# The ends of two attentions: where the zero fills stand, how the norm scales are made, when the last output products begin

### Which function is being tuned?

```python
x = layernorm(x + ssm(x))                       # the scan
x = layernorm(x + cross_attention(x, context))  # 16 heads of 128, 8 key heads, no causal mask
h = x + self_attention(rmsnorm(x, norm1_w))     # 16 heads of 128, 4 key heads, rope, causal
x = layernorm(h + moe(rmsnorm(h, norm2_w)))     # top 2 of 8 experts

def layernorm(x): return (x - mean(x)) / sqrt(var(x) + 1e-5)
def rmsnorm(x, w): return x * rsqrt(mean(x * x) + 1e-5) * w
```

### What does the change do?

The 14 zero fills move from the end of the cross attention's SyncE program to the start of the self attention's, behind its first weight load. In the cross attention's end the second norm's scale, until now a power of a value made from the first power's result, becomes one power of var(1 + eps) + eps squared, made for four rows at once in the first half; VectorE centres the rows and multiplies by the weight, and ScalarE applies the scales (`norm_rows`, `norm_x`). In both attentions the last output projection is cut by heads: `first_parts` runs the products of the heads that are ready ahead of the last value product, into four PSUM banks (one of them the tail of the last scores bank), and `last_output` adds the rest behind it.

```diff
@@ buffers
+        acc = [psS[-1][:, NB * 512 - 512:NB * 512], psJ[1], psJ[0], psJ[2]]
-            wide_bank = [psS[i][:, k * 512:(k + 1) * 512] for i in range(2) for k in range(2)]
+            wide_bank = [psS[i][:, k * 512:(k + 1) * 512] for i in range(2) for k in range(2)][0:3]
@@ SyncE
             load_wo(0)
+            for dst, src, arrived in clear:
+                sp.dma_start(dst, src).then_inc(arrived, 16)
...
                 for i in range(NT):
                     sp.wait_ge(ln_done, i + 1)
                     sp.dma_start(keep[:, i, :], X[:, i, :]).then_inc(kept, 16)
-                for dst, src, arrived in clear:
-                    sp.dma_start(dst, src).then_inc(arrived, 16)
                 sp.wait_ge(kept, 16 * NT)
@@ GpSimd (waits left out)
-                for i in range(NT):
-                    nc.gpsimd.tensor_scalar(ve[:, row], mv[:, i, 1:2], EPS, 1.0, ALU.add, ALU.mult).then_inc(ve_done, 1)
-                    nc.gpsimd.tensor_tensor(rstd[:, row], ve[:, row], half_power[:], ALU.pow).then_inc(rstd_done, 1)
-                    nc.gpsimd.tensor_scalar(ms[:, row], mv[:, i, 1:2], rstd[:, row], rstd[:, row], ALU.mult,
-                                            ALU.mult).then_inc(ms_done, 1)
-                    nc.gpsimd.tensor_scalar(me[:, row], ms[:, row], EPS, 1.0, ALU.add, ALU.mult).then_inc(me_done, 1)
-                    nc.gpsimd.tensor_tensor(rr[:, row], me[:, row], half_power[:], ALU.pow).then_inc(rr_done, 1)
+                def both_scales(n, a, e):
+                    nc.gpsimd.tensor_scalar(me[:, a:e], mv[:, a:e, 1], 1.0 + EPS, EPS * EPS, ALU.mult,
+                                            ALU.add).then_inc(me_done, 1)
+                    nc.gpsimd.tensor_tensor(rr[:, a:e], me[:, a:e], half_power[:, 0:e - a], ALU.pow).then_inc(rr_done, 1)
...
+                both_scales(0, 0, 4)
+                own_scale(0, 0, 4)
...
@@ TensorE
+            def last_output(t, gs):
+                for g in gs:
+                    for q, (ho, hw) in enumerate(PAIRS):
+                        last = nc.tensor.matmul(acc[t][:, :], OT[1][:, ho, g, t * P:(t + 1) * P], WO[:, hw, g, :],
+                                                start=(g + q == 0), stop=(g == groups - 1 and q == 2))
...
+            early = list(range(groups - 2 if causal else groups - 1))
+            def first_parts():
...
+                pe.wait_ge(o_lo, h * groups + len(early))
+                pe.wait_ge(masked, (h + 1) * NS)
+                for t in range(TPB):
+                    if t:
+                        pe.wait_ge(job_free, jobs_before(h) + t + 1)
+                    last_output(t, early)
...
+                    if last and j == NS + TAIL - 1 - TPB:
+                        first_parts()
...
-            for t in range(TPB):
-                h = 2 * kv_heads - 1
-                output(h, 1, t, jobs_before(h) + JO + t, psJ[(1, 0, 2, 1)[t]])
+            if causal:
+                pe.wait_ge(o_lo, o_all - 1)
+                last_output(0, [groups - 2])
+                last_output(1, [groups - 2])
+                pe.wait_ge(o_lo, o_all)
+                last_output(0, [groups - 1])
+                for t in range(1, TPB):
+                    if t + 1 < TPB:
+                        last_output(t + 1, [groups - 2])
+                    last_output(t, [groups - 1])
+            else:
+                for i in range(3):
+                    norm_pe(pe, i)
+                pe.wait_ge(o_lo, o_all)
+                last_output(0, [groups - 1])
+                norm_pe(pe, 3)
+                for t in range(1, TPB):
+                    last_output(t, [groups - 1])
@@ ScalarE: norm_rows scales the centred rows, norm_x writes the normed rows
+                nc.scalar.activation(xw[i % 4], xw[i % 4], ACT.Identity, scale=rr[:, i:i + 1]).then_inc(xw_done, 1)
...
+                nc.scalar.activation(X[:, i, :], X[:, i, :], ACT.Identity, bias=shift[:, i:i + 1],
+                                     scale=rstd[:, i:i + 1]).then_inc(ln_done, 1)
@@ VectorE: norm_apply's two passes become one
-                nc.vector.tensor_scalar(X[:, i, :], X[:, i, :], mv[:, i, 0:1], rstd[:, i:i + 1], ALU.subtract,
-                                        ALU.mult).then_inc(ln_done, 1)
...
-                nc.vector.scalar_tensor_tensor(out=xw[i % 4], in0=X[:, i, :], scalar=rr[:, i:i + 1], in1=wb[:],
-                                               op0=ALU.mult, op1=ALU.mult).then_inc(xw_done, 1)
+                nc.vector.scalar_tensor_tensor(out=xw[i % 4], in0=X[:, i, :], scalar=mv[:, i, 0:1], in1=wb[:],
+                                               op0=ALU.subtract, op1=ALU.mult).then_inc(centred, 1)
@@ the calls
-                          tail=(norm1_w, X2, own_weights, own_loads, cleared))
+                          tail=(norm1_w, X2, own_weights, own_loads))
...
-                      lambda b, t: causal[:, S - (t + 1) * P:S], None, (ropeC, ropeS), ready=True)
+                      lambda b, t: causal[:, S - (t + 1) * P:S], None, (ropeC, ropeS), ready=True, clear=cleared)
```

More of the change, by code:

```diff
@@ L699, in head_loads, with attention @@
              Wv[:, bass.ds(kv * HD, HD)].rearrange("(k p) c -> p k c", p=P))]
-def attention(nc, name, X, XT, KVT, identF, weights, Wq, Wk, Wv, Wo, kv_heads, groups, keys, mask_of, flag, rope, ready=False, tail=None):
+def attention(nc, name, X, XT, KVT, identF, weights, Wq, Wk, Wv, Wo, kv_heads, groups, keys, mask_of, flag, rope, ready=False, tail=None, clear=()):
     NS = groups * TPB
@@ L811, in attention @@
         if tail is not None:
-            norm_w, keep, (WNraw, WN, next_in), next_loads, clear = tail
+            norm_w, keep, (WNraw, WN, next_in), next_loads = tail
             wb = sb("wb", [P, D], F32)
             stats, mv = sb("stats", [P, NT, 6], F32), sb("mv", [P, NT, 2], F32)
-            half_power = sb("half_power", [P, 1], F32)
-            ve, rstd, ms, me, rr = (sb(n, [P, NT], F32) for n in ("ve", "rstd", "ms", "me", "rr"))
+            half_power = sb("half_power", [P, TPB], F32)
+            ve, rstd, negm, shift, me, rr = (sb(n, [P, NT], F32) for n in ("ve", "rstd", "negm", "shift", "me", "rr"))
             xw = [SC[i][:, k * D:(k + 1) * D] for i in range(2) for k in range(2)]
-            wide_bank = [psS[i][:, k * 512:(k + 1) * 512] for i in range(2) for k in range(2)]
+            wide_bank = [psS[i][:, k * 512:(k + 1) * 512] for i in range(2) for k in range(2)][0:3]
             half_done, wb_in, stats_done, mv_done, ve_done, rstd_done, ln_done = (
                 s("half_done"), s("wb_in"), s("stats_done"), s("mv_done"), s("ve_done"), s("rstd_done"), s("ln_done"))
-            ms_done, me_done, rr_done, xw_done, kept, next_hi, next_lo = (
-                s("ms_done"), s("me_done"), s("rr_done"), s("xw_done"), s("kept"), s("next_hi"), s("next_lo"))
+            negm_done, shift_done, me_done, rr_done, centred, xw_done, kept, next_hi, next_lo = (
+                s("negm_done"), s("shift_done"), s("me_done"), s("rr_done"), s("centred"), s("xw_done"), s("kept"),
+                s("next_hi"), s("next_lo"))
+            rr_after = (1, 1, 1, 1, 2, 3, 4, 5)
+            shift_after = (1, 1, 1, 1, 2, 2, 3, 3)
             as4 = lambda ap: ap[:, :].rearrange("p (k t) -> p k t", k=DC)
@@ L985, in _ @@
                 pool.wait_ge(half_done, 1)
-                for i in range(NT):
-                    row = slice(i, i + 1)
-                    pool.wait_ge(mv_done, i + 1)
-                    nc.gpsimd.tensor_scalar(ve[:, row], mv[:, i, 1:2], EPS, 1.0, ALU.add, ALU.mult).then_inc(ve_done, 1)
-                    pool.wait_ge(ve_done, i + 1)
-                    nc.gpsimd.tensor_tensor(rstd[:, row], ve[:, row], half_power[:], ALU.pow).then_inc(rstd_done, 1)
-                    pool.wait_ge(rstd_done, i + 1)
-                    nc.gpsimd.tensor_scalar(ms[:, row], mv[:, i, 1:2], rstd[:, row], rstd[:, row], ALU.mult,
-                                            ALU.mult).then_inc(ms_done, 1)
-                    pool.wait_ge(ms_done, i + 1)
-                    nc.gpsimd.tensor_scalar(me[:, row], ms[:, row], EPS, 1.0, ALU.add, ALU.mult).then_inc(me_done, 1)
-                    pool.wait_ge(me_done, i + 1)
-                    nc.gpsimd.tensor_tensor(rr[:, row], me[:, row], half_power[:], ALU.pow).then_inc(rr_done, 1)
+                def both_scales(n, a, e):
+                    pool.wait_ge(mv_done, e)
+                    nc.gpsimd.tensor_scalar(me[:, a:e], mv[:, a:e, 1], 1.0 + EPS, EPS * EPS, ALU.mult,
+                                            ALU.add).then_inc(me_done, 1)
+                    pool.wait_ge(me_done, n + 1)
+                    nc.gpsimd.tensor_tensor(rr[:, a:e], me[:, a:e], half_power[:, 0:e - a], ALU.pow).then_inc(rr_done, 1)
@@ new lines, in own_scale @@
+                def own_scale(n, a, e):
+                    nc.gpsimd.tensor_scalar(ve[:, a:e], mv[:, a:e, 1], EPS, 1.0, ALU.add, ALU.mult).then_inc(ve_done, 1)
```

(97 more changed lines are left out.)

### What does the profiler show before the change?

The page is one execution under the profiler, slowest core; times in us unless marked ns, Lnnn a source line. Parts: engine busy times, 40 slices in busy tenths (PEclk is TensorE's granted clock), DMA queues, the critical chain, the costliest instruction groups (busy, mean ns, idle before and its releaser), DMA issues. The chain is left out here.

```text
span 1542.7 us, 25207 instructions
## 1 busy us (share of the span) xinstructions
PE 1378.4 (89%) x8067; PEld 736.4 (48%) x8067; DVE 1048.5 (68%) x1978; ACT 807.4 (52%) x1446; POOL 391.5 (25%) x599
## 2 busy tenths in 40 slices
PE   7989999999999999984879999987489999999971
PEld 4444444444444444431445555543256666666640
DVE  5857777777777777774678878784675565555554
ACT  5446666666666666640375656573254444344420
POOL 5402020111111111142574736450560000000124
PEclk9999999999999999986999999998689999999986
DMA  8236767676767576866335334353437345355334
GB/s 240 49 75 118 150 112 154 106 154 113 147 113 149 109 154 111 179 128 223 61 69 131 73 96 98 71 98 61 171 131 272 130 175 186 147 201 200 99 87 126
DMA packets 422077, 203.16 MB, mean 132 GB/s; under 512 B 369360, under 2 KB 383696, under 8 KB 422000
## 3 DMA queue, kind: packets, MB, share of 16 engines
q1 hardware_dynamic: 418224, 191.75, 51.3%
q0 software_dynamic: 3200, 10.49, 2.2%
q10 hardware_dynamic: 576, 0.00, 0.0%
HBM read 90.33 MB, written 18.55 MB: 71 GB/s over the span
## 5 line engine op out<-in xcount | busy, mean ns | idle before, releaser
L1266 DVE SCALAR_TENSOR_TENSOR X<-xa_SC,xa_rs,X 128x1024 f16<-128x1024 f32 x128 | 164.4, 1284 | 98.5 <-issue 97.8
L1146 ACT ACTIVATE X<-xa_SC,xa_rs 128x1024 f16<-128x1024 f32 x128 | 147.1, 1149 | 110.8 <-POOL xa_rs L959 110.8
L1044 PE MATMUL xa_psS<-xa_KT,xa_QT 128*128 128x512 f16 x768 | 186.4, 379 | 6.2 <-DVE xa_mn L1303 4.8
L1056 PE MATMUL xa_psO<-xa_PT,xa_V 128*128 128x512 f16 x768 | 173.4, 383 | 10.4 <-DMA xa_PT<-X 10.4
L959 POOL TENSOR_SCALAR xa_rs<-xa_rc,flag 128x1 f32<-128x1 f32 x128 | 34.2, 267 | 516.7 <-DVE xa_rc L1259 516.7
L1303 DVE CUSTOM_DVE_ANT_0 xa_SC<-xa_psS,maskb 128x1024 f32<-128x1024 f32 x128 | 154.9, 1210 | 4.5 <-PE xa_psS L1044 2.4
L1168 ACT ACTIVATE xa_SC<-xa_SC,xa_mn 128x1024 f32<-128x1024 f32 x128 | 145.5, 1136 | 13.4 <-DVE xa_mn L1303 13.3
L1677 PE MATMUL rmoe_psU<-rmoe_XGT,W 128*128 128x352 f16 x768 | 127.0, 314 | 6.4 <-issue 6.4
L1677 PE MATMUL rmoe_psG<-rmoe_XGT,W 128*128 128x352 f16 x768 | 126.7, 315 | 2.9 <-DVE rmoe_XGT L1760 1.5
L1782 DVE TENSOR_TENSOR rmoe_HF<-rmoe_psU,rmoe_SG 128x352 f32<-128x352 f32 x64 | 33.6, 524 | 137.5 <-ACT rmoe_SG L1734 133.7
L1692 PE MATMUL rmoe_psY<-W,rmoe_HT 128*128 128x512 f16 (+1 forms) x576 | 126.8, 379 | 0.0
(11 more groups left out here) (240 smaller groups left out, 2388.7 us busy)
## 6 DMA issues: line engine op xcount, KB each, us to landing
W13raw<-in_L_ffn_w_dram SPq DMA_DIRECT2D x16, 2048.0 KB, 12.2
W2raw<-in_L_ffn_w_dram SPq DMA_DIRECT2D x8, 2048.0 KB, 8.3
expert_rows_dram<-zeros SPq DMA_DIRECT2D x11, 512.0 KB, 5.2
xa_WPraw<-in_L_xattn_Wq_dram SPq DMA_DIRECT2D x8, 512.0 KB, 4.7
xa_WOraw<-in_L_xattn_Wo_dram SPq DMA_DIRECT2D x8, 512.0 KB
sa_WPraw<-in_L_ffn_wq_dram SPq DMA_DIRECT2D x4, 1024.0 KB, 7.6
sa_WOraw<-in_L_ffn_wo_dram SPq DMA_DIRECT2D x4, 1024.0 KB
expert_out_dram<-X SPq DMA_DIRECT2D x16, 256.0 KB, 2.0
```

The lines of the kernel that those rows point to most:

```text
L1044: last = nc.tensor.matmul(psS[j % NSC][:, c:c + cw], QT[b][:, hq, g, t * P:(t + 1) * P], KT[b][:, hk, c:c + cw], start=(q == 0), stop=(q = ...
L1056: last = nc.tensor.matmul(psO[:, c:], V[b][:, hv, blk, :], PT[g % NPT][:, blk, hp, c:], start=(blk + q == 0), stop=(blk == NBLK - 1 and q ...
L1146: nc.scalar.activation(PN[j % NPN][:, 0:w // P, 0, :], by_block(SC[j % NSC], w), ACT.Identity, scale=rs[:, j % 4:j % 4 + 1]).then_inc(norm ...
L1266: nc.vector.scalar_tensor_tensor(out=PN[j % NPN][:, 0:w // P, 1, :], in0=by_block(SC[j % NSC], w), scalar=rs[:, j % 4:j % 4 + 1], in1=PN[j ...
```

### How fast was the old version?

| | us |
|---|---|
| Time, median of 3 runs | 1536.17 |
| The profiled execution's own time | 1544.87 |
| Span of its profile | 1542.7 |
| TensorE matmul busy | 1378.4 (89%) |
| VectorE busy | 1048.5 (68%) |
| ScalarE busy | 807.4 (52%) |
| GpSimd busy | 391.5 (25%) |

### What happened to the run time?

Faster: a run takes 1.3% less time than it did.

The changed kernel takes 1515.81 us (the median of 4 runs, 1513.04 to 1517.19) against 1536.11 for the kernel before (4 runs): 20.3 us less between the medians, a ratio of 0.9873 with a 95% interval of 0.9853 to 0.9893, which is 16.4 to 22.6 us.

A forecast was written before the change was run, and what follows sets the result against it. The prediction took two block ends as the bound: SyncE's zero fills in the cross attention's, a serial TensorE chain in the self attention's. 12 + 9 + 2 = 23 us less gave 1513 us, range 1505 to 1523.

The forecast's parts named there:

- The zero fills: Cross attention's end: with SyncE's fills behind the barrier, the self attention's start moves from 724.1 to about 712, 12 us.
- The norm rows: Cross attention's end: one VectorE pass less per tile and earlier output products save about 2 us; the store may take it back.
- The self attention's end: Its serial chain shortens by 9 us: 7.6 from output products moved into TensorE's idle time, 1.5 from a faster value product.
- One or two us more from a shorter idle ahead of the self attention: Start of the self attention: a shorter TensorE idle before it may give 1 to 2 us more.
- The way to the other side: Self attention's first transposes: fills ahead in the same queue land late over the first heads, giving back 25 us: 1538 us.

### Why was the prediction right, and what it mis-sized?

The measured time lies inside the range, 2.8 us above the point, and the main cause is the one forecast. SyncE's 14 zero fills held the barrier at the cross attention's end: without them there, the next block's first product came 13.2 us earlier. And the self attention's last output products stood in a chain behind the last value product: with half of them ahead of it, that end took 9.7 us less in the profiles.

*The zero fills: 12 us forecast.* Right, and the largest part. With the fills' move alone the kernel took 1518.63 us, 15.0 less than before, and the time from the end of the cross attention's last value product to the self attention's first product fell from 33.6 to 20.4 us. With all of the change except this move that stretch took 36.7 us and the time was 1528.67.

*The norm rows: 2 us earlier, which the store of the normed rows (a DMA copy from `X` to `X2`) may take back, so counted as nothing.* The mechanism was right, but the store took back more than was gained. Counted from the last value product's end, the last split came 1.9 us earlier (19.64 to 17.76 us), as forecast. But the normed rows are now written by ScalarE behind its casts and scalings, the last store issue ends 18.9 us after that product instead of 15.9 with the fills alone moved, and the block ends with the store's landing. The sum is 1.4 us lost: 21.9 against 20.4. Writing the last two rows one cast earlier gave those back (20.4), although the last split then came 0.4 later. So in no run did the new norm scales, the moved row passes and the early products of this end together shorten the block; they were not run apart from each other.

*The self attention's end: 9 us forecast, 7.6 by moved work and 1.5 by the clock.* 9.7 were measured in the profiles, and this part alone brought the kernel to 1523.01, 10.6 less than before. When TensorE was kept busy in the gap but all 48 products were still done behind, the stretch was 15.4 us, against 8.9 with the change: the moved work is 6.5, not 7.6, since the forecast priced each product at the mean of a row (0.254 us) that ran at a granted clock of 0.86, while 6.5 us for the 30 moved products is 0.216 each, at 1.00. The value product's 1.6 by the clock is as forecast. The other 1.7 is the clock in the 48 products of the profile of before (12.18 us), which the kernel with only the fills moved, without early products, ran in 10.52. It is not the change's, so that 9.7 lies so close to 9 is in part luck.

*One or two us more from a shorter idle ahead of the self attention.* Not there. The stretch from the self attention's first product to its first scores was 0.8 us shorter, but it does not follow the idle time ahead of it: behind 2.37 us of idle time it took 22.55 us (only the fills moved), behind 20.33 it took 22.50 (all but the fills moved), behind 5.47 (the whole change) 22.16. What the 0.8 is due to stays open.

*The way to the other side, fills that delay the self attention's transposes.* It did not come about. The first value product there waited 1.08 us for its transposes instead of 0.63, but 0.66 with only the fills moved and 1.00 with all but the fills moved, so the fills are not the cause; from the first scores to the last value product it took 322.2 us with only the fills moved and 321.6 before.

So the sum is -13.2 for the fills, +1.4 for the norm rows' store and -9.7 for the self attention's end, or -21.5; the other stretches add 0.7, and the medians differ by 20.3. The two parts run by themselves gave 15.0 and 10.6, together 25.6. Of the 5.3 too much, the profiles explain the 1.4 us of the store, which neither run has, and the 1.7 of the clock, which is counted in both; the rest lies within the intervals of those runs (2.8 and 2.9 us to either side).

### What carries over to other kernels?

Work that nobody in a block waits for costs whatever of its issue time reaches past the block's own work when it stands last in front of a barrier (13.2 of the fills' 16.6 us here), and can cost next to nothing behind it, where the engines have other work: look for the engine that comes last there, and move what it does. When a row pass goes to another engine, follow what else hangs on its result, here a store whose landing the barrier waits for, and write that first. Products that need only finished heads belong into the wait for the last one, where the block ends with these products: in the self attention that gave 6.5 us, while at the cross attention's end, which the rows' store closes, the same cut gave nothing that can be seen.

### What did the runs show of the hardware?

The wait for a store's landing had one length here: from the end of the last store issue to SyncE's first instruction of the next block it took 2.91 us in the changed kernel, 2.91 in the one that writes the last two rows ahead of the last cast, and 2.90 in the one that does all 48 products behind. Of this 1.8 us is SyncE's wait for the store. The profile's list of transfers gives 2.3 us from issue to landing for these 256 KB. With the fills alone moved, where the store was early, the next block began 1.0 us behind the last split (708.98 to 710.01). The Trainium skill, page "DMA: Bandwidth & Descriptors", section "Anatomy of one DMA", gives for a transfer issued by GpSimd about 2.0 us plus its bytes at 436 GB/s, which is an estimate of 2.6 us for 256 KB. The 2.3 measured here are of copies between two SBUF tiles that SyncE issued, and lie 0.3 below it.

SyncE's issuing of the fills looks paced by the transfers, though no run tested this: in the kernel before, 11 fills of 512 KB took 13.11 us to issue (1.19 each), while the DMA engines moved 361 GB/s at a busy share of nine tenths and more. Behind the barrier the first took 0.63 us and all 11 took 10.77, and one fill took 9.2 us from issue to landing (the median) instead of 5.2.

The early products in front of the cross attention's last value product did not keep TensorE's clock, those in the self attention did. Windows of the changed kernel (start:end, length, then busy time and instructions of TensorE, its weight loads, VectorE, ScalarE and GpSimd, then granted clock, DMA share, GB/s): the cross attention's last value product, and the self attention's with the products behind it:

```profile
683.30:691.26 7.96, 7.96 (x24) 3.05 (x25) 1.37 (x3) 2.56 (x4) 2.72 (x5) 0.64 0.01 2
1058.23:1065.50 7.27, 7.14 (x36) 3.21 (x36) 2.69 (x4) 0.60 (x1) 0.00 (x0) 1.00 0.00 0
```

and the two last value products of the kernel before:

```profile
682.67:690.50 7.83, 7.83 (x26) 3.10 (x27) 3.25 (x6) 0.00 (x0) 6.50 (x13) 0.68 0.30 110
1068.65:1072.01 3.36, 3.36 (x12) 1.54 (x12) 0.00 (x0) 0.00 (x0) 0.00 (x0) 0.50 0.00 0
```

Of the clock's two levels (1.2 and 2.4 GHz, 0.50 and 1.00 here) it was mostly at the lower behind 4.25 us of idle time (0.64 in the mean), at the upper behind 0.96 us (1.00), and at the lower behind 6.10 us (0.50). In four kernels with the same 4.25 us that same product took 8.12, 7.03, 6.71 and 7.96 us, so single executions differ by over 1 us there, and a stretch is better counted from its end.

In the profile of before TensorE stood idle in seven gaps between products of the last expert, 6.4 us in all, with nothing that the profile shows as waited for; that stage took 10 us longer there than in the other profiles. Two lines from its timeline:

```profile
1472.72 0.31 PE L1677 MATMUL rmoe_psU<-rmoe_XGT,W 128*128 128x352 f16 x1 [0.96 <-issue]
1473.43 0.32 PE L1677 MATMUL rmoe_psU<-rmoe_XGT,W 128*128 128x352 f16 x1 [0.41 <-issue]
```

None of the six other profiles shows such gaps there, and its cause stays open; whoever compares single profiles has to take it out first.
